# The last two halves of a grouped scan layer: an order, PSUM banks and buffers of their own

## The diff under test

The order of the jobs of halves 14 and 15 is written out on every engine. Diag 14 and gate 14 change places. Decay and mix of half 15, and the low parts of gate 14, are made some tiles earlier; the gate splits of half 15 stand in tile 71 ahead of its first tap. Gate 15, diag 15, out 14 and out 15 write to the banks of the projections instead of misc_bank. The high and low parts of y of half 15 have buffers of their own (over the conv slots that are free), its gate is kept in out_half, and its y is summed, gated, turned and split in two parts of 256 channels. The output sums of halves 14 and 15 stay in PSUM, and each is multiplied by the norm's factor and added to acc from there. The diff, without new semaphores and lines that only rename a bank:

```diff
@@ -110,13 +110,16 @@
 
...
     jobs += [("prefix", p) for p in pair_at(k, 5) if p % 4 != 1]
-    return jobs + [("gate", h) for h in half_at(k, 4)]
+    jobs += [("gate", h) for h in half_at(k, 4) if h < H1]
+    return jobs + [("diag", H1)] * (k == N_TILES - 2)
 
...
 def end_jobs(k):
...
     jobs = [("turn", 1)] * (k == 3)
-    jobs += [("diag", h) for h in half_at(k, 4)] + [("prefix", p) for p in pair_at(k, 4) if p % 4 == 1]
+    jobs += [("gate", H1)] * (k == N_TILES - 2)
+    jobs += [("diag", h) for h in half_at(k, 4) if h < H1]
+    jobs += [("prefix", p) for p in pair_at(k, 4) if p % 4 == 1 and p < LAST_PAIRS]
     jobs += [("c", g) for g in b_at(k, 0)]
...
     return jobs + [("out", h) for h in half_at(k, 8)]
@@ -124,12 +127,14 @@
 
...
 H1, H2 = HALVES - 2, HALVES - 1
-LAST_JOBS = [("turn", N_TILES - 2), ("prefix", PAIRS - 2), ("turn", N_TILES - 1),
-             ("gate", H2), ("yt", H1), ("prefix", PAIRS - 1), ("diag", H2), ("out", H1), ("yt", H2), ("out", H2)]
+LAST_PAIRS = PAIRS - 3
+LAST_JOBS = [("turn", N_TILES - 2), ("prefix", PAIRS - 3), ("gate", H2), ("turn", N_TILES - 1), ("prefix", PAIRS - 2),
+             ("yt", H1), ("diag", H2), ("prefix", PAIRS - 1), ("last_yt", 0), ("out", H1), ("last_yt", 1), ("out", H2)]
+PROJ_JOBS = [("gate", H2), ("diag", H2), ("out", H1), ("out", H2)]
 
...
 MISC_JOBS = [j for k in range(N_TILES) for j in mid_jobs(k) + end_jobs(k) if j[0] != "turn"]
-MISC_JOBS += [j for j in LAST_JOBS if j[0] != "turn"]
+MISC_JOBS += [j for j in LAST_JOBS if j[0] in ("prefix", "yt")]
 
...
@@ -183,6 +188,11 @@
         wo_raw = sb("wo_raw", [P, WO_RAW_SLOTS, 512])
...
         wo_lo = sb("wo_lo", [P, WO_SLOTS, D_MODEL], F32R)
+        last = ExitStack()
+        sb("under_last_y", [P, (N_TILES - 1) % CONV_SLOTS * TOKENS], F32, last)
+        last_y_hi = sb("last_y_hi", [P, 4 * P], F32R, last)
+        last_y_lo = sb("last_y_lo", [P, 4 * P], F32R, last)
+        last.close()
         conv = sb("conv", [P, CONV_SLOTS, TOKENS])
...
@@ -221,6 +231,7 @@
         f_silu = decay[:, 0, 0:512]
...
         z = gate
+        last_gate = out_half
 
...
@@ -351,6 +369,13 @@
         def per_head(ap, chunks):
...
 
+        def small_bank(kind, i):
+
+            if (kind, i) in PROJ_JOBS:
+                n = PROJ_JOBS.index((kind, i))
+                return proj[n // 2][:, n % 2 * HALF:n % 2 * HALF + HALF]
+            return misc_bank[MISC_JOBS.index((kind, i)) % 2][:, :]
+
         def out_raw(t):
...
@@ -575,8 +600,12 @@
                     gated(h)
...
                     for h in half_at(k, lag):
-                        gate_lo(4 * h + 2 * (lag - 2))
-                        gate_lo(4 * h + 2 * (lag - 2) + 1)
+                        if h < H1:
+                            gate_lo(4 * h + 2 * (lag - 2))
+                            gate_lo(4 * h + 2 * (lag - 2) + 1)
+                if k == N_TILES - 3:
+                    for t in range(4 * H1, 4 * H1 + 4):
+                        gate_lo(t)
                 for lag in (5, 6):
...
                         split_out_lo(4 * h + 2 * (lag - 5))
@@ -585,18 +614,20 @@
                     if h % 2:
...
 
+            gate_lo(4 * H2)
+            gate_lo(4 * H2 + 1)
             hidden_lo(N_HID - 3)
...
             split_out_lo(4 * H1 + 1)
-            gate_lo(4 * H2)
-            gate_lo(4 * H2 + 1)
             gated(H1)
...
             split_out_lo(4 * H1 + 3)
-            for t in range(4 * H2, 4 * H2 + 4):
-                split_out_lo(t)
+            split_out_lo(4 * H2)
+            split_out_lo(4 * H2 + 1)
             root(GROUPS - 1)
+            split_out_lo(4 * H2 + 2)
+            split_out_lo(4 * H2 + 3)
             for n in range(2):
...
@@ -725,22 +756,35 @@
 
             def gate_silu(h):
                 act.wait_ge(gate_done, h + 1)
-                if h:
+                if h == H2:
+                    act.wait_ge(acc_ready, GROUPS - 1)
+                elif h:
                     act.wait_ge(yg_ready, h)
-                nc.scalar.activation(gate[:, :], misc_bank[MISC_JOBS.index(("gate", h)) % 2][:, :], ACT.Silu).then_inc(gate_ready, 1)
+                nc.scalar.activation(last_gate[:, :] if h == H2 else gate[:, :], small_bank("gate", h)[:, :], ACT.Silu).then_inc(gate_ready, 1)
 
             def high_part(h):
...
                     act.wait_ge(out_done, h)
-                g, src = h // 2, misc_bank[MISC_JOBS.index(("yt", h)) % 2]
+                g, src = h // 2, small_bank("yt", h)
                 for q in range(4):
...
 
+            def last_high_part(half):
+                act.wait_ge(last_yt_done, half + 1)
+                act.wait_ge(turn_done, N_TILES)
+                for q in (2 * half, 2 * half + 1):
+                    w = GW_COL + 4 * (H2 % 2) + q
+                    nc.scalar.activation(last_y_hi[:, q * P:q * P + P], turn_bank[half][:, q % 2 * P:q % 2 * P + P], ACT.Copy,
+                                         scale=par[:, GROUPS - 1, w:w + 1]).then_inc(last_yhi_ready, 1)
+
             def square_sum(h):
 
-                act.wait_ge(yg_ready, h + 1)
+                if h == H2:
+                    act.wait_ge(last_y_ready, 2)
+                else:
+                    act.wait_ge(yg_ready, h + 1)
                 if h:
...
@@ -750,9 +794,10 @@
             def split_out_hi(t):
...
                 act.wait_ge(loaded, count)
-                if t >= 4 * H2:
-                    act.wait_ge(tile_done, N_TILES)
+                if t == 4 * H2 + SPLIT_SLOTS:
                     act.wait_ge(prefix_done, 4 * (GROUPS - 1))
+                elif t >= 4 * H2:
+                    act.wait_ge(tile_done, N_TILES - SPLIT_SLOTS + t - 4 * H2 + 1)
                 elif t >= WO_SLOTS:
...
                     act.wait_ge(wolo_ready, t - WO_SLOTS + 1)
@@ -792,12 +837,19 @@
                     for h in half_at(k, lag):
...
                         split_out_hi(4 * h + 2 * (lag - 5) + 1)
+                if k == N_TILES - 1:
+                    gate_silu(H1)
                 if k and not after_decays:
...
                 for h in half_at(k, 4):
-                    gate_silu(h)
+                    if h < H1:
+                        gate_silu(h)
                 for h in yt_at(k, 1):
                     high_part(h)
+                if k == N_TILES - 1:
+                    for t in range(4 * H2, 4 * H2 + 4):
+                        gate_hi(t)
+                    hidden_hi(N_HID - 3)
                 if k:
...
                 for h in yt_at(k, 0):
@@ -813,6 +865,8 @@
                     decays(h)
...
                     square_sum(h)
+                if k == N_TILES - 3:
+                    decays(H2)
 
             def int_weights(part, tiles, done):
                 for i in tiles:
@@ -820,24 +874,21 @@
                     w = f_raw[:, i, part, :]
...
 
-            hidden_hi(N_HID - 3)
             split_out_hi(4 * H1)
             split_out_hi(4 * H1 + 1)
-            decays(H2)
-            for t in range(4 * H2, 4 * H2 + 4):
-                gate_hi(t)
             silu(N_TILES - 1)
+            gate_silu(H2)
             hidden_hi(N_HID - 2)
+            hidden_hi(N_HID - 1)
             split_out_hi(4 * H1 + 2)
-            hidden_hi(N_HID - 1)
-            gate_silu(H2)
             split_out_hi(4 * H1 + 3)
...
                 split_out_hi(t)
+            last_high_part(0)
             square_sum(H2)
-            high_part(H2)
+            last_high_part(1)
             int_weights(0, range(F_IN_H), fgate_ready)
...
@@ -1024,11 +1075,20 @@
                     return
...
                 nc.vector.tensor_tensor(out_half[:, :], out_half[:, :], src[:, :], ALU.add).then_inc(half_ready, 1)
+                mean_square(h)
+
+            def mean_square(h):
+                g = h // 2
                 dve.wait_ge(sq_ready, h + 1)
...
                 nc.vector.tensor_scalar(ms_col, ms_col, 1.0 / GROUP_CH, EPS, ALU.mult, ALU.add).then_inc(ms_ready, 1)
+
+            def gate_low(q):
+                dve.wait_ge(ghi_ready, 4 * H2 + q + 1)
+                nc.vector.tensor_tensor(flat(g_lo[:, q, :, :]), flat(g_raw[:, q, :, :]), flat(g_hi[:, q, :, :]).bitcast(F32),
+                                        ALU.subtract).then_inc(glo_ready, 1)
 
             def add_group(g):
                 dve.wait_ge(rstd_ready, g + 1)
@@ -1042,19 +1102,29 @@
                 for h in half_at(k, 9):
...
                 for h in half_at(k, 3):
-                    mixes(h)
+                    if h < H1:
+                        mixes(h)
+                if k == N_TILES - 2:
+                    from_prefix(PAIRS - 4)
+                    mixes(H2)
+                    within_chunk(H1)
                 for g in b_at(k, 2):
...
                     hidden(m)
+                if k == N_TILES - 3:
+                    mixes(H1)
                 for h in half_at(k, 10):
...
                 if k == N_TILES - 1:
-                    within_chunk(H1)
+                    add_group(GROUPS - 2)
```

(107 more changed lines are left out.)

## The program it belongs to

```python
proj = einsum('bso,od', rmsnorm(x) * norm_w, in_proj_w)      # gate | hidden, B, C | dt
hBC = silu(causal_conv(hBC, conv_w, conv_b))
dt = softplus(dt + dt_bias); A = -exp(A_log)
M = einsum('bcihn,bcjhn->bcijh', C, B) * L
Y_diag = einsum('bcijh,bcjhp->bcihp', M, hid * dt)           # within the chunk
Y_off = einsum('bclhn,bchpn,bhcl->bclhp', C, prev_states, exp(A_cs))   # from the chunks before
yg = (Y_diag + Y_off + D * hid) * silu(gate)
y = yg * rsqrt(mean(yg * yg over a group) + EPS) * gnorm_w
x = layernorm(2 * x + y @ out_proj_w.T)
x = layernorm(x + (silu(x @ w_gate.T * s_gate) * (x @ w_up.T * s_up)) @ w_down.T * s_down)
```

## Where the time went without the edit

| | before |
|---|---|
| time, median of 3 (lowest, highest) | 784.39 us (783.82, 786.02) |
| the profiled execution: time | 782.89 us |
| its span on the slowest core (all cores) | 781.2 us (778.0 to 781.2) |
| TensorE matmul busy | 749.7 us (96%) |
| VectorE busy | 515.3 us (66%) |
| ScalarE busy | 501.8 us (64%) |
| GpSimd busy | 447.2 us (57%) |
| mean granted clock of TensorE, by core | 0.988 to 0.994 |
| DMA | 75.69 MB, mean 97 GB/s |

### One profiled run, no edit

How to read it: one execution, slowest core, us unless ns; L and a number is a source line. 1 busy time by engine, 2 the same in 40 slices (tenths; PEclk the granted TensorE clock), 3 DMA queues, 4 the chain that set the end, 5 groups by cost and what they waited for, 6 DMA issues and landing times. The chain is left out here.

```text
span 781.2 us, 12112 instructions; the slowest of 8 cores (778.0 to 781.2 us)
## 1 busy us (share of the span) xinstructions
PE 749.7 (96%) x4374; PEld 645.2 (83%) x4374; DVE 515.3 (66%) x763; ACT 501.8 (64%) x807; POOL 447.2 (57%) x323
## 2 busy tenths in 40 slices
PE   6999999999999999999999999999999999996896
PEld 5778888888888888888888888888888888886784
DVE  2688666567665876677756866677756776578533
ACT  4857667584948567585839576666748585757440
POOL 3233866576655775675736765585747756478300
PEclk9999999999999999999999999999999999999999
DMA  7421053535362245335253326225353525115920
GB/s 199 130 94 45 27 109 101 103 82 119 81 125 68 63 74 134 69 81 123 81 122 81 75 62 146 62 64 122 82 121 83 105 61 132 41 31 133 333 99 13
DMA packets 36571, 75.69 MB, mean 97 GB/s; under 512 B 4512, under 2 KB 5024, under 8 KB 36512
## 3 DMA queue, kind: packets, MB, share of 16 engines
q1 hardware_dynamic: 36512, 74.92, 39.5%
HBM read 74.57 MB, written 0.33 MB: 96 GB/s over the span
## 5 line engine op out<-in xcount | busy, mean ns | idle before, releaser
L900 DVE SCALAR_TENSOR_TENSOR conv<-proj,par,conv 128x1023 f32<-128x1023 f32 (+2 forms) x216 | 276.6, 1281 | 109.7 <-ACT conv L672 104.6
L1148 PE MATMUL proj<-h_hi,w_hi 128*128 128x512 f32 x584 | 235.1, 403 | 1.1 <-DVE conv L900 0.9
L507 POOL TENSOR_TENSOR w_lo<-w_raw,w_hi 128x512 fp32r<-128x512 f32 x72 | 94.2, 1308 | 241.2 <-ACT w_hi L623 241.2
L1148 PE MATMUL proj<-h_hi,w_lo 128*128 128x512 f32 x584 | 230.9, 395 | 0.0
L1148 PE MATMUL proj<-h_lo,w_hi 128*128 128x512 f32 x584 | 230.6, 395 | 0.0
L672 ACT ACTIVATE conv<-proj,par 128x1024 f32<-128x1024 f32 x72 | 86.7, 1204 | 117.4 <-PE proj L1148 117.4
L528 POOL TENSOR_TENSOR hs_lo<-hs_f,hs_hi 128x896 fp32r<-128x896 f32 x63 | 135.7, 2153 | 5.1 <-ACT hs_hi L706 5.0
L1148 PEld LDWEIGHTS proj<-h_hi,w_lo 128*128 128x128 f32 x584 | 109.6, 188 | 26.4
L1148 PEld LDWEIGHTS proj<-h_hi,w_hi 128*128 128x128 f32 x584 | 109.7, 188 | 24.4 <-issue 1.7
L1148 PEld LDWEIGHTS proj<-h_lo,w_hi 128*128 128x128 f32 x584 | 109.9, 188 | 22.1
L678 ACT ACTIVATE conv<-conv 128x1024 f32<-128x1024 f32 x72 | 76.3, 1059 | 68.8 <-DVE conv L900 68.6
(11 more groups left out here) (166 smaller groups left out, 1162.3 us busy)
## 6 DMA issues: line engine op xcount, KB each, us to landing
w_raw<-in_w SPq DMA_DIRECT2D x72, 256.0 KB, 5.4
g_raw<-in_w SPq DMA_DIRECT2D x64, 256.0 KB, 4.3
wo_raw<-out_w SPq DMA_DIRECT2D x60, 256.0 KB, 3.5
f_raw<-w_ffn SPq DMA_DIRECT2D x11, 768.0 KB, 11.8
decay<-cs_rows SPq DMA_DIRECT2D x16, 512.0 KB, 8.3
xs<-x SPq DMA_DIRECT2D x4, 512.0 KB, 6.7
w_c<-in_w SPq DMA_DIRECT2D x8, 256.0 KB, 5.4
w_raw<-out_w SPq DMA_DIRECT2D x4, 256.0 KB, 7.2
```

The costliest lines, as they stand in the source:

```text
L507: nc.gpsimd.tensor_tensor(flat(w_lo[:, n % SPLIT_SLOTS, :, :]), w_raw[:, n % RAW_SLOTS, :], flat(w_hi[:, n % SPLIT_SLOTS, :, :]).bitcast(F ...
L900: nc.vector.scalar_tensor_tensor(dst[:, back:], src[:, 0:TOKENS - back], tap_col(g, ct, TAPS - 1 - back), dst[:, back:], ALU.mult, ALU.add)\
L1148: ins = nc.tensor.matmul(out_ap, lhs[a](i), rhs[b](i), start=j == 0, stop=j == len(products) - 1)
```

## On the chip

Change in run time: -0.9%.

The changed kernel takes 777.35 us (median of 4 runs, 776.31 to 779.15) beside 784.96 us of the kernel before (4 runs, 783.82 to 786.02). The ratio is 0.991, with a 95% interval of 0.9885 to 0.9936: 0.6% to 1.2% faster. The forecast was 773, range 769 to 779. Launches in which the cores of a die showed a lower granted clock, and which took 4 to 11% longer, are left out of every median, range and ratio in this document.

What follows compares the result with a forecast made beforehand. TensorE was taken to bound the kernel until projections stop (about 702 us); the stretch behind was to end at 728.5 instead of 741.4, up to 13 us less; allowing for stalls and stretched steps, 11 us: 773 us, range 769 to 779.

Steps and rivals of the forecast that it cites:

- Step one: On ScalarE, the last tile's silu was to start at about 709.2 instead of 713.7, some 4.4 us off the path.
- step four: In the last three tiles, moved decay, gate splits, mix and gate low parts may hold up projections by 1 to 2 us.
- Step two: From the last turn to the accumulation ahead of the layernorm: a sum of TensorE's ordered jobs, ending at 728.5 instead of 741.4.
- the last two terms: End of the stretch: prefix 31 at 720 to y's low parts at 724.5, then to the last accumulation at 728.5.
- the term ahead of these two: From the last turn to the end of prefix 31: 9.5 us, with that prefix ending at 720.
- The last term: After y's low parts at 724.5: last products behind GpSimd's late weight splits by 727.5, one 0.76 us accumulation, end 728.5.
- Step three: At the end of the stretch, y goes by pairs and one 0.76 us accumulation from PSUM replaces an add and column work.
- Step five: The FFN behind the last accumulation was expected to move as a whole, its first weight loads starting earlier, behind gate 15.

## Afterwards

### Why the prediction was right, and where it was not

The forecast was 773 us, 11 us less, and 7.6 us less was measured. The direction and the range held, and so did the place, the stretch behind the last projection. The account of how the gain arises held in part.

**The main cause.** Most of the gain comes from diag 15 standing ahead of prefix 31, for which it needs a PSUM bank of its own. Before, its sum stood behind the scaling of prefix 31: on core 6 VectorE waited 1.6 us for diag 15 and added it in 0.7, and from the scaling of the last prefix to the gated y it took 5.9 us. With the new order and the banks, and y still as a whole, that stretch took 2.9 us on core 6; 2.3 of the 3.0 saved are the wait and the add, the rest is the sum with the part from the chunks before, 0.7 us instead of 1.5. With y in two parts as well it took 1.4. Counted from one fixed point in each core to the last accumulation (medians of the cores in one launch of each kernel: 71.9 us before, 66.2 changed), the order with the banks is worth 4.4 us (67.5, with y as a whole and the old sums), and the direct sums and y by parts 1.3. "The order" is here the whole new order with the buffers that go with it; diag 15 alone was not put back, and that its place is what counts is read from these rows.

Singly, the order without the banks gave 0.7 us in these medians (71.2) and the banks without the order 0.1 (71.8). By the times of the kernel the order alone took 2.8 us off (781.93 beside 784.68 us, ratio 0.9961) and the banks alone nothing (783.88 beside 783.83, ratio 0.9998). Each leaves something behind. Without banks diag 15 waits 2.8 us for the bank, prefix 31 stands behind it, and on core 6 TensorE's granted clock falls to 0.50, which is 1.2 GHz. Without the order diag 15 stays behind prefix 31, and on six of eight cores the granted clock around the last output projection was 0.88. On cores where the clock stayed at 1.00 in these places, the order alone gave 3.0 us (core 0) and the banks alone 1.6 (cores 3 and 5). So neither is worthless by itself; much of what each gives alone was lost to the clock in these launches.

**Step one, the silu: the failed step.** The prediction had the last tile's silu start at about 709.2 and took 4.4 us off the path for it, as ScalarE no longer had decay and gate splits in front. Of the 5.6 us by which the last accumulation on core 6 missed the prediction's 728.5 (it ended at 734.12), 3.8 are here: the turn was to start at 710.5 and started at 714.27. ScalarE was indeed free, idle 5.46 us. But the silu started at 712.37, and the last turn only 0.3 us earlier by the median. The prediction had left the taps where they were, ending at 708.8. The change puts two low parts of gate 15 (4.29 us, beside GpSimd's) on VectorE just ahead of them, and the turn waits for VectorE's hidden step behind the taps. With those low parts given to GpSimd the last turn came 2.5 us earlier on every core, and the kernel took 779.06 us, no less than the changed one. The taps then waited for ScalarE's first tap, which is step four. So an engine was cleared that was then not the last to be ready. The Trainium skill, "SBUF — State Buffer", section "SBUF: two separate sides", says that VectorE with two SBUF inputs and GpSimd hold their shared port pair one at a time, for a whole instruction. The trace agrees: on core 6 VectorE's two low parts ended 0.55 us behind GpSimd's subtractions both times, at 714.40 behind 713.85 before (2.49 us for the two), and at 708.51 behind 707.96 here, where GpSimd had one more subtraction in line (4.29 us).

**Step two, the stretch behind the turn.** From the start of the last turn to the last accumulation the prediction had 18 us where 26.6 stood, and 19.9 were measured on core 6 (714.27 to 734.12). Right in size were the last two terms: from the last prefix to the last low part of y 4.5 expected and 4.75 measured, from there to the end 4.0 and 4.1. The second of them is luck in part: the last products ended 1.95 us behind the low part, where 3.0 had been expected, and the accumulation ended 2.1 us behind them instead of 1.0. The sum has no term for the place of diag 15, the main source of the gain. Too small was the term ahead of these two: 9.5 us from the last turn to the end of the last prefix, where it took 11.0. The granted clock was 0.57 from 714 to 718 us, behind the 2.6 us wait, so the turn took 1.94 us and not 1.0, and TensorE waited 1.1 us for the bank of prefix 30. On cores 4 and 7 the clock stayed at 1.00 behind the same wait, and the last accumulation ended at 65.3 instead of 66.2 to 66.6. The last term hid a bound that the prediction had not named: VectorE's five casts of FFN weights (2.63 us on core 6) stand ahead of the last two accumulations. With the low parts of the gate on GpSimd the last low part came 1.8 us earlier and the accumulation not at all; with the casts put behind as well the accumulation ended 3.5 us earlier than in the changed kernel.

**Step three, direct sums and y by parts.** These were taken as part of the sum without a size of their own. Together they are worth 1.3 us at the accumulation (66.2 against 67.5); the times of the two kernels, 777.35 and 779.75 us, have intervals that overlap.

**Step four, stalls of the last projections.** 1 to 2 us were allowed. No stall of TensorE by decay, mix or gate splits is among its waits, save 1.1 us for the low parts of gate 15, and 0.6 for an earlier gate that stood there before as well. The first tap of the last tile starts 2.2 us later on core 6, as diag 14 (1.9 us) now comes ahead of it. That is a little over the allowance.

**Step five, that the FFN moves as a whole.** It did: 39.8 us from the last accumulation to the end before and after on core 6. It did not always go on moving. When the accumulation came 3.5 us earlier still, two cores of the profiled launch ran the FFN at a granted clock of 0.81 and took 47.0 us for it, while core 7, at 1.00, took 40.3; the kernel took 778.65 us (775.49 to 781.61). So 773 was not reached even with an accumulation 3.5 us earlier. Why the clock fell on those cores, and not on core 7 with the same program, stays open.

### What to carry to other kernels

Before counting on an engine that a change clears, follow the released instruction's other inputs and look at what the change has put in front of them. A job that needs no late input belongs ahead of the one that does, but with a buffer of its own: to the last accumulation the order alone gave 0.7 us, the buffer alone 0.1, and both 4.4. Read such a sum with the granted clock beside it, since where the clock stayed up the order alone gave 3.0 and the buffer alone 1.6. Work that only the next stage needs must not stand in an engine's queue ahead of the last step of this one, least of all where it can wait for a DMA.

### What the runs showed of the hardware

- A short wait of TensorE was paid twice: 2.8 us idle, then a granted clock of 0.50 (1.2 GHz), at which diag 15 took 3.67 us instead of 1.90. It is not paid everywhere: on another core of the same launch the same 2.8 us were followed by a granted clock of 1.00, and diag 15 took 2.00 us.
- The granted clock also stood at 0.81 for 20 us and more, with TensorE busy throughout: 117 products against 141 on another core in the same 20 us. The products of the last output projection on core 4 were an even 0.26 us apart, against 0.23 at full clock, so the engine did not change between a slow and a fast product there. The Trainium skill, "TensorE: Matmul & The Clock Gate", section "Seeing it yourself", has a peak-current limit take the whole die to 13/16 of the clock (81.2%), a third state beside full and half rate. The level agrees with the 0.81 measured; but two of the die's four cores stood at it and the two others at 1.00 in the same 20 us. Its cause was not tested.
- The split of a hidden tile (128 x 896) took VectorE 1.09 us where GpSimd stood idle for the first half of it, and 2.73 us where GpSimd was subtracting too.
